# Moving a broadcast, a group-norm chain and a final add between engines in a fused retention and mixture-of-experts layer

### Which function is being tuned?

```python
xn = _layernorm(x, axis=-1)
# retention: 16 heads of 64, decay mask D, then a group norm per head over (64, L)
scores = jnp.einsum('bhle,bhme->bhlm', Q, K) * Dm[None] / math.sqrt(HEAD_DIM)
out = jnp.einsum('bhlm,bhme->bhle', scores, V)
c = (c - mean) / jnp.sqrt(var + EPS)      # per head
s = (c * gn_weight + gn_bias) @ Wout
# 16 experts, top-4 weights in combine, every expert on every token
for e in range(E):
    y_e = jax.nn.silu(xf @ w_gate[e].T) * (xf @ w_up[e].T) @ w_down[e].T
    out = out + combine[:, e:e + 1] * y_e
x = x + s * _silu(out)
```

### What does the change do?

Three places change. In the layer norm, Ln, multiply by -0.5 and Exp become Sqrt and a reciprocal, and the two rows reach all partitions by matmuls with a row of ones and copies from PSUM, in place of broadcast reads from DRAM. The group norm's function is split: its statistics matmuls stay behind the transposes, the rest is issued behind the score loop. The last addition moves from VectorE to GpSimd.

```diff
-        q("scalar", lambda e: e.activation(msqrow[0:1, :], msqrow[0:1, :], AF.Ln),
+        q("scalar", lambda e: e.activation(msqrow[0:1, :], msqrow[0:1, :], AF.Sqrt),
           reads=[A(SBF + 2048, 2048)], writes=[A(SBF + 2048, 2048)])
-        q("vector", lambda e: e.tensor_scalar(out=msqrow[0:1, :], in0=msqrow[0:1, :],
-                                              scalar1=-0.5, scalar2=None, op0=ALU.mult),
-          reads=[A(SBF + 2048, 2048)], writes=[A(SBF + 2048, 2048)])
-        q("scalar", lambda e: e.activation(msqrow[0:1, :], msqrow[0:1, :], AF.Exp),
+        q("vector", lambda e: e.reciprocal(msqrow[0:1, :], msqrow[0:1, :]),
           reads=[A(SBF + 2048, 2048)], writes=[A(SBF + 2048, 2048)])
...
-        q("sync", lambda e: e.dma_start(
-            out=rstdB, in_=lnrows_d[0, 0:L].unsqueeze(0).broadcast_to([128, L])),
-          reads=["lnra"], writes=[A(UP, 2048)], dma=True)
-        q("sync", lambda e: e.dma_start(
-            out=mrstdB, in_=lnrows_d[0, L:2 * L].unsqueeze(0).broadcast_to([128, L])),
-          reads=["lnrb"], writes=[A(UP + 2048, 2048)], dma=True)
+        for half in range(2):
+            bsrc = msqrow if half == 0 else mrow
+            skey = A(SBF + 2048, 2048) if half == 0 else A(SBF, 2048)
+            dst = rstdB if half == 0 else mrstdB
+            dkey = A(UP, 2048) if half == 0 else A(UP + 2048, 2048)
+            pb = 2048 if half == 0 else 0
+            for tc in range(4):
+                q("tensor", lambda e, bsrc=bsrc, tc=tc, pb=pb: e.matmul(
+                    PS[:, pb + tc * 512:pb + (tc + 1) * 512], onesrow[0:1, :],
+                    bsrc[0:1, tc * 512:(tc + 1) * 512], start=True, stop=True),
+                  reads=[skey, A(P2 + 288, 128)], writes=[P(pb + tc * 512, 512)])
+            for tc in range(4):
+                q("scalar", lambda e, dst=dst, tc=tc, pb=pb: e.copy(
+                    dst[:, tc * 512:(tc + 1) * 512], PS[:, pb + tc * 512:pb + (tc + 1) * 512]),
+                  reads=[P(pb + tc * 512, 512)], writes=[dkey])
...
-        def emit_gn(hp):
-            ob = hp % 2
-            OKEY = A(O0 if ob == 0 else O1, 2048)
+        def emit_gn_mm1(hp):
             for h01 in range(2):
...
+        def emit_gn(hp):
+            ob = hp % 2
+            OKEY = A(O0 if ob == 0 else O1, 2048)
             q("scalar", lambda e: e.copy(gn_row[0:1, 0:2], PS[0:1, 3072:3074]),
...
                 if asub >= 4:
-                    emit_gn(hp - 1)
+                    emit_gn_mm1(hp - 1)
...
                 drain_routing(5)
+            if hp >= 1 and asub >= 4:
+                emit_gn(hp - 1)
             ob = hp % 2
...
             emit_gn_stats(npairs - 1)
+            emit_gn_mm1(npairs - 1)
             emit_gn(npairs - 1)
...
-                    q("vector", lambda e, ot=ot, fb=fb: e.tensor_tensor(
+                    q("gpsimd", lambda e, ot=ot, fb=fb: e.tensor_tensor(
                       t1f[fb], t1f[fb], xfin[fb], op=ALU.add),
```

### Where does the old version spend its time?

One profiled execution on the slowest core, in us unless ns is written; L12 is line 12 of the kernel. 1 busy time (PEld: TensorE's weight loads), 2 busy tenths in 40 slices (PEclk: granted clock), 3 DMA queues, 4 the chain that ended last, 5 costly groups with the idle time before them and its releaser, 6 DMA issues.

```text
span 2357.6 us, 25195 instructions; the slowest of 8 cores (2315.2 to 2357.6 us)
## 1 busy us (share of the span) xinstructions
PE 1975.0 (84%) x8792; PEld 871.5 (37%) x8792; DVE 915.3 (39%) x1311; ACT 446.9 (19%) x1043; POOL 125.6 (5%) x116
## 2 busy tenths in 40 slices
PE   5905757876787686959999999999999999999983
PEld 0202323333333332424444444444444444444431
DVE  0173640332133210425354344445434435444446
ACT  0103244344434431000100100000000010010011
POOL 0053000000000000000000000000000000000000
PEclk9957657656665687979999999999999999999997
DMA  4017001001100044041463574364244134524215
GB/s 145 0 36 90 5 10 16 8 8 14 14 1 1 6 54 57 4 59 5 59 58 11 58 62 9 56 62 56 13 58 63 9 55 63 39 28 59 45 36 214
DMA packets 100864, 97.12 MB, mean 41 GB/s; under 512 B 45796, under 2 KB 88196, under 8 KB 97412
## 3 DMA queue, kind: packets, MB, share of 16 engines
q0 software_dynamic: 96032, 76.32, 28.3%
q1 hardware_dynamic: 4710, 19.19, 2.4%
HBM read 154.90 MB, written 8.54 MB: 69 GB/s over the span
## 4 chain that ended last, share of the span: by engine, by line
PE 75%; issue 8%; DVE 6%; ACT 5%; DMA 4%; POOL 1%; DVEq 0%; ACTq 0%; SPq 0%; POOLq 0%
PE parena L892 18%; PE parena L902 18%; PE parena L934 17%; PE parena L712 8%; PE parena L840 3%; PE parena L812 2%; PE parena L820 2%; DMA arena<-combt 2%; ACT arena L741 1%; PE parena L734 1%; ACT arena L792 1%; PE parena L382 1%; PE parena L373 1%; PE parena L725 1%; DVE arena L797 1%
## 5 line engine op out<-in xcount | busy, mean ns | idle before, releaser
L892 PE MATMUL parena<-arena 128*128 128x512 bf16 x2048 | 460.2, 383 | 34.1 <-issue 34.1
L934 PE MATMUL parena<-arena 128*128 128x512 bf16 x2048 | 452.6, 383 | 21.7 <-DVE arena L946 21.7
L902 PE MATMUL parena<-arena 128*128 128x512 bf16 x2048 | 455.5, 380 | 5.9 <-issue 4.0
L909 DVE TENSOR_TENSOR arena<-arena 128x512 f32<-128x512 f32 x256 | 159.8, 686 | 582.2 <-ACT arena L898 514.5
L898 ACT ACTIVATE arena<-parena 128x2048 f32<-128x2048 f32 x64 | 120.2, 1878 | 1216.1 <-PE parena L892 1188.9
L946 DVE TENSOR_TENSOR arena<-parena,arena 128x2048 f32<-128x2048 f32 x120 | 274.9, 2291 | 137.1 <-PE parena L934 137.1
L892 PEld LDWEIGHTS parena<-arena 128*128 128x128 bf16 x2048 | 201.8, 99 | 282.5 <-issue 45.7
L934 PEld LDWEIGHTS parena<-arena 128*128 128x128 bf16 x2048 | 201.8, 99 | 269.9 <-issue 33.7
L902 PEld LDWEIGHTS parena<-arena 128*128 128x128 bf16 x2048 | 200.8, 98 | 250.0 <-issue 10.5
L712 PE MATMUL parena<-arena 128*128 128x512 bf16 x768 | 183.8, 405 | 41.5 <-DMA arena<-wq 41.5
L916 DVE TENSOR_TENSOR arena<-arena,parena 128x512 bf16<-128x512 f32 x256 | 158.7, 682 | 109.1 <-PE parena L902 109.1
(11 more groups left out here) (135 smaller groups left out, 909.0 us busy)
## 6 DMA issues: line engine op xcount, KB each, us to landing
arena<-wg POOLq DMA_DIRECT2D x16, 1024.0 KB, 39.6
arena<-wu POOLq DMA_DIRECT2D x16, 1024.0 KB, 43.7
arena<-wd POOLq DMA_DIRECT2D x16, 1024.0 KB, 21.0
arena<-xT SPq DMA_DIRECT2D x8, 1024.0 KB, 12.1
arena<-combt POOLq DMA_DIRECT2D x16, 512.0 KB, 35.3
arena<-xT POOLq DMA_DIRECT2D x8, 1024.0 KB, 8.2
out<-arena SPq DMA_DIRECT2D x8, 1024.0 KB, 4.3
arena<-wvk POOLq DMA_DIRECT2D x8, 512.0 KB, 6.3
```

The costliest lines, as they stand in the source:

```text
L892: q("tensor", lambda e, it=it, d=d, tc=tc, buf=buf: e.matmul(PS[:, tc * 512:(tc + 1) * 512], wgt[buf][:, d * 512 + it * 128:d * 512 + (it ...
L902: q("tensor", lambda e, it=it, d=d, tc=tc, buf=buf: e.matmul(PS[:, 2048 + tc * 512:2048 + (tc + 1) * 512], wut[buf][:, d * 512 + it * 128: ...
L909: q("vector", lambda e, tc=tc: e.tensor_tensor(sgf[:, tc * 512:(tc + 1) * 512], sgf[:, tc * 512:(tc + 1) * 512], combB[:, c2 * 512:(c2 + 1 ...
L934: q("tensor", lambda e, ot=ot, it=it, tc=tc, buf=buf, po=po: e.matmul(PS[:, po + tc * 512:po + (tc + 1) * 512], wdt[buf][:, it * 1024 + ot ...
```

### How long did it take before?

| what | value |
|---|---|
| time, median of 2 runs | 2368.14 us (2361.46 to 2374.81) |
| the profiled execution's own time | 2359.17 us |
| its span on the slowest core | 2357.6 us |
| TensorE matmul busy | 1975.0 us (84%) |
| VectorE busy | 915.3 us (39%) |
| ScalarE busy | 446.9 us (19%) |
| GpSimd busy | 125.6 us (5%) |
| chain that ended last | PE 75%, issue 8%, DVE 6%, ACT 5%, DMA 4%, POOL 1% |

### Did it help?

Run time went down by 1.3%.

The changed kernel takes 0.9865 of the time of the kernel before, 95% interval 0.9803 to 0.9928: of 2360.7 us that is 32 us less, between 17 and 47 us. The profiled execution took 2321.94 us against 2359.17. Executions disturbed by a lower clock on some cores are left out of the ratio.

A forecast was written before the change was run, and what follows sets the result against it. TensorE was taken to set the end, with waits running through other engines' serial steps where the change acts. Layer norm +8, group norm -23 and end -13 summed to -28 us: 2340 us, range 2318 to 2360.

The forecast's parts named there:

- The three forecast mechanisms: Layer norm 8 us lost, group norm over seven pairs 23 us gained, end 13 us gained.
- The layer norm: Before the projections: DRAM trip, multiply and Exp go, a 13 us reciprocal and matmuls come; GpSimd starts later, 8 us lost.
- The group norm: Seven head pairs: score loop starts 7.7 us sooner, chain returns ahead of output loop for 4.5; 3.3 each, 23 us gained.
- The end: Last output tiles: 6.9 us each instead of 9.07, GpSimd's add fitting beside; 15 us gained, 2 given back, 13 net.
- The strongest way to a slower time: End: PSUM accumulation waits for GpSimd, 15 us lost; with 17 us reciprocal, half group-norm gain, 2380 us; slower given 0.04.
- The step that failed: Whole kernel: TensorE sets the end, but serial steps of other engines pass their gains or losses to it; sum -28 us.

### Why was the prediction right, and what its sum left out?

The time was forecast 1.2% shorter and came out 1.35% shorter (ratio 0.9865, interval 0.9803 to 0.9928). The three mechanisms forecast held to within 5 us each, but they are only part of the cause: the largest single item in the gain was in no term of the sum, and that the total came out near is in part luck.

**The main cause.** On the slowest cores the span fell by 37.2 us. The three forecast mechanisms make 26.9 of it: 18.6 from the head pairs and 13.5 from the end, less 5.2 lost in the layer norm. The output projection, which the diff doesn't touch, gave 25.5 us, and the experts took 15.0 back. Before, TensorE stands still for 22.27 us in the middle of the output projection because its next block of instructions doesn't arrive: a broadcast of the combine weights in about 1,900 packets of some 256 bytes runs for 45 us, no instruction block moves in that time, and TensorE starts again 1.3 us after the block has landed. The new broadcast matmuls, 16 matmul records and 16 weight loads ahead of everything, shift where TensorE's blocks begin; the block then lands just ahead of the burst. Three runs show it. With only these eight matmuls put into the kernel before, unread, it took 0.9847 of its time, and the projection 56.5 us instead of 82.1. With the whole change except the new layer norm, the pause was back (22.12 us), behind the same 6075th record of TensorE, and the projection took 81.4 us. With TensorE's stream as before but the broadcasts of the first two experts cut to 8 of 128 partitions, the pause was gone, at 0.9864 of the time. On a core with no such loss in the experts (core 1) the span fell by 59.4 us, 34.5 of them from these two stages.

The Trainium skill, "Runtime: NRT & Kernel Launch", section "Instruction fetch mechanics", says that each engine's instructions are refilled in blocks of 16 KiB, 256 instructions, over a DMA queue, and that this is mostly hidden. The trace agrees on the size (16 KB in one packet, and pauses whole multiples of 256 records apart), and 32 more instructions are then an eighth of a block; it doesn't agree that the refill is hidden: here one costs 22.27 us.

**The layer norm: forecast 8 us lost, measured 5.2.** The reciprocal was estimated at 13 us from a single operation over 16 elements and took 12.94. GpSimd's first multiply was forecast for 149 to 153 us and started at 151.19. The copy of the first row was estimated about 6 us behind the reciprocal; it was 8.2 us, because the clock stayed at half: the eight matmuls took 13.98 us, 1.75 us each, at a granted clock of 0.50, against 0.86 at 1.00 in the stage that computes the routing. GpSimd's share then took 37.4 us instead of 39.0, and the first weight load behind it landed in 5.60 us instead of 6.87, which gave 2.8 us back.

**The group norm: forecast 23 us gained, measured 18.6 with the rest of the pairs.** The last full pair fell from 78.3 to 75.4 us on core 1, 2.9 where 3.3 was forecast, and most others that work off a group norm by 2.2 to 3.3. The pair that ends the routing gained only 0.1 us (80.4 to 80.3), and it had been counted like the others. The chain itself returned as forecast, ahead of the output loop, where TensorE waits 3.75 and 0.70 us for it; 4.5 was forecast.

**The end: forecast 13 us gained, measured 13.5.** A tile takes 6.82 us where 6.9 was forecast, and GpSimd's add 4.51 where about 4.4 was, a figure that no row before shows: there its operations took 6.54 us, beside VectorE. The strongest way to a slower time, that the accumulation from PSUM waits for GpSimd, didn't come about: it runs 2.28 us beside the add. Only the product with two inputs from SBUF was drawn out, from 2.29 to about 2.45 us. The Trainium skill, "GPSIMD Engine Reference", section "1. Specifications", says that GpSimd contends with VectorE's instructions that have two SBUF inputs. The trace agrees: the product is drawn out, and the accumulation, with one input in PSUM, isn't.

**The step that failed** is the first: that the time moves by what the touched steps gain or lose. The sum put the stages behind them at nothing, without a reason, although the profile before shows a chain piece of 22.27 us called "issue" in the output projection. The runs showed in its place that this piece goes when TensorE's instruction blocks shift, which is worth 25.5 us. Without that item the sum of 28 us was right to within 2 us (26.9). That the total is near as well is luck: on the slowest core the experts took 15.0 us of it back. TensorE stood idle there for 50.1 us, against 40.1 before, and its matmuls took 5 us longer, at a mean granted clock of 0.981 against 0.984. Its pauses without a releaser ahead of the gate matmuls had shrunk only from 34.1 to 28.7 us, and 14.7 us of waiting for VectorE's products came on top, which themselves waited for the combine weights to land. On core 1 these were 11.2 and 10.0 us, and the experts took 10.6 us less than before. Why the waits are longer on one core than on another stays open.

### What carries over to other kernels?

A piece of "issue" of ten or more microseconds on TensorE, in the middle of a run of like matmuls, is worth a look at the instruction queue: if a block lands just before TensorE starts again, and none landed while a burst of small packets ran, the engine waited for its own program. Counting the engine's records up to each pause tests it: here the longest stood whole multiples of 256 apart. Such a wait can move when instructions are added or removed ahead of it, so two versions can differ by 1.5% for a reason that has nothing to do with what was edited, as 32 unread instructions showed here (0.9847); adding the same instructions with no use for them separates the two. A broadcast in small packets that runs beside a long stream of matmuls can cost more than its bytes: while 0.5 MB of it moved, no instruction block did for 45 us.

### What did the runs show of the hardware?

- A block of TensorE's instructions waits behind a burst of small packets: none moved between 855 and 900 us, and the engine stood still for 22.27 us. Cutting two such bursts to a sixteenth took both pauses away. Whether the number, the size or the bytes of the packets do it was not separated, and why a block waits while the 16 DMA engines are busy 31% of the time stays open.
- TensorE ran on for 52 us, from 838.2 to 890.27 us, between one block's landing and its pause for the next, and restarted 1.3 us after a block had landed at 902.2 us.
- The f32 matmuls over a single partition ran 13.8 us without a break at a granted clock of 0.50, the lower of the two levels, behind 21.43 us of an idle TensorE; f32 matmuls of 512 columns over 128 partitions, which followed others without a break, ran at 1.00 from 87.5 to 114.7 us in the same kernel. Which of the two differences decides was not tried.
- A reciprocal over 2048 elements on one partition takes 12.94 us, 6.3 ns an element, where a product of that size takes 2.28 us.
- A two-input f32 operation of GpSimd takes 6.54 us a 128x2048 tile (a multiply) when VectorE keeps working on two SBUF inputs, and 4.51 us (an add) mostly beside an accumulation from PSUM.
